# Two recurrent stages of a five-stage kernel: products on 32-row tiles, a scan over two steps at once, and a new order of the projections

## The edit

- Value spread and read-out sums use 32 rows or 32 columns of the array, four such tiles side by side in different PSUM banks or partitions; the features of a block are laid out so that this is possible (the weights are permuted to match). `vsel` and `osel` shrink from 8 to 2 matrices.
- Four mixing products read 32 rows each of one LoRA result, side by side. The LoRA product is split as xn @ w1 + sx @ (maa_x * w1), so `xx` is gone; its second half (for the gate) comes later.
- The scan works on two steps at once: 8 units of 448 columns, not 16 of 224; the last unit is split again.
- Key, value and the first decay block come first and the scan starts; receptance, gate, and the second blocks of key and value follow while it runs. Key and value of block 0 are each formed as xn @ W + part @ W. GpSimd forms two of the mixed inputs and the gate's, and the received keys.
- In stage b five key products stand ahead of the transposes, two inside the scan, and all nine value products behind it. Projection weights have their own semaphore and are loaded first.

```diff
-        xx = sb("xx", [P, KC, N])
-        part = sb("part", [P, 2, KC, N])
-        mixed = sb("mixed", [P, 2, KC, N])
+        part = [sb(f"part{j}", [P, KC, N]) for j in range(5)]
+        mixed = [sb(f"mixed{j}", [P, KC, N]) for j in range(5)]
-        w = sb("w", [P, KC, N])
+        w = sb("w", [P, KC, 2 * N])
-        state = sb("state", [P, STATES, N])
-        rs = sb("rs", [P, READ_OUTS, N])
+        state = sb("state", [P, SLOTS, 2 * N])
+        rs = sb("rs", [P, SLOTS, 2, N])
...
+                def spread_values(k, turn):
+                    pe.wait_ge(s["first_states"], SLOTS * k + 3 + turn)
+                    for q in range(P // TILE):
+                        jj = (q + turn) % 2
+                        u, i = place_of(q, jj)
+                        own = slice(TILE * q, TILE * q + TILE)
+                        to = steps_of(SCAN_AT[HS // 2 * k + u])[:, i].rearrange("p (b l) -> p b l", l=L)
+                        mm = pe.matmul(to[:, :, 1:L], vsel[own, jj], by_batch(vt[own, k])[:, :, 0:L - 1],
+                                       start=True, stop=True)
+                    return mm
+                def sum_states(k, jj):
...
+                    for q in range(P // TILE):
+                        u, i = place_of(q, jj)
+                        mm = pe.matmul(ps[TILE * q:TILE * q + TILE, Y_AT[k], 0:N], osel[:, jj],
+                                       rs[:, (HS // 2 * k + u) % SLOTS, i], start=(jj == 0), stop=(jj == 1),
+                                       skip_group_check=True)
+                    mm.then_inc(made["sum"], 1)
...
+                for k in range(KC):
+                    pe.wait_ge(used["xt"], k + 1)
+                    add_product(LORA[0], w1, xn, 0, k, k == 0, False)
+                pe.wait_ge(s["scaled_w"], KC)
+                for k in range(KC):
+                    pe.wait_ge(s["sx"], 2 * k + 2)
+                    mm = add_product(LORA[0], w1m, sx, 0, k, False, k == KC - 1)
+                mm.then_inc(made["lora"], 1)
+                pe.wait_ge(proj.loaded, proj.count)
+                add_product(KEYS_AT[0], wk, xn, 0, 0, True, False)
+                pe.wait_ge(used["lora"], 1)
+                for k in range(KC):
+                    for j in MIX[:4]:
+                        own = slice(TILE * j, TILE * j + TILE)
+                        mm = pe.matmul(bank(MIX_AT[j], N, k * N), w2[own, j, k * P:(k + 1) * P], th[own, 0],
+                                       start=True, stop=True)
...
+                project("dec1", DECAY, dw1, mixed[DEC], 0)
+                add_part("key", KEYS_AT[0], wk, KEY, 0)
+                pe.matmul(bank(DECAYS[0]), dw2[:, 0:P], hw[:], start=True, stop=True).then_inc(made["dec2"], 1)
+                add_part("val", VALS_AT[0], wv, VAL, 0)
+                pe.matmul(bank(DECAYS[1]), dw2[:, P:2 * P], hw[:], start=True, stop=True).then_inc(made["dec2"], 1)
+                first_states(0, (0, 1, 2))
+                spread_values(0, 0)
+                first_states(0, (3,))
+                spread_values(0, 1).then_inc(made["vb"], 1)
+                project("rec", RECS[0], wr, mixed[REC], 0)
+                # then: second LoRA half, val 1, gate mix, key 1, spread of block 1, rec 1, sum_states(0, 0),
+                # bonus 0, sum_states(0, 1), bonus 1, sum_states(1, 0), dev 0, gate 0 and 1, sum_states(1, 1), dev 1
...
+                def keys_times_values(u):
+                    kv = steps_of(SCAN_AT[u]).rearrange("p j (b l) -> p j b l", l=L)
+                    dve.tensor_tensor(kv, kt[:, k, :, 0:L].unsqueeze(1).to_broadcast([P, 2, CB, L]), kv, ALU.mult)
+                def scan(u):
+                    if u >= SLOTS:
+                        dve.wait_ge(s["rs"], u - SLOTS + 1)
+                    dve.tensor_tensor_scan(state[:, u % SLOTS], w[:, k], bank(SCAN_AT[u], 2 * N), 0.0, ALU.mult, ALU.add)
...
+                def read_out(u):
+                    pool.wait_ge(used["rec"], k + 1)
+                    pool.wait_ge(s["state"], u + 1)
+                    pool.tensor_tensor(rs[:, slot], rt[:, k].unsqueeze(1).to_broadcast([P, 2, N]),
+                                       state[:, slot].rearrange("p (j n) -> p j n", j=2), ALU.mult)
+                add_to_part(KEY, 1)
+                add_to_part(VAL, 2)
+                read_out(0)
+                read_out(1)
+                received_keys(0)
+                read_out(2)
+                pool.tensor_tensor(part[GATE][:], part[GATE][:], sx[:], ALU.mult).then_inc(s["pool_mixed"], 1)
+                read_out(3)
+                pool.tensor_tensor(mixed[GATE][:], part[GATE][:], xn[:], ALU.add).then_inc(s["pool_mixed"], 1)
+                read_out(4)
+                received_keys(1)
+                read_out(5)
+                read_out(6)
+                pool.tensor_tensor(rs[:, SLOTS - 1, 0], rt[:, 1], state[:, SLOTS - 1, 0:N], ALU.mult)
```

More of the change, by code:

```diff
@@ L1032 @@
 N = CB * L
-PU = min(2, CP)
-NAT = CP // PU
 HS = 8
-MIX = (1, 0, 2, 3, 4)
+GQ, GN = 4, N // 4
+LN_EPS = 1e-5
 VEC = ("ln1_w", "ln1_b", "ln2_w", "ln2_b", "maa_x", "m0", "m1", "m2", "m3", "m4", "td", "gn_w", "gn_b", "u",
        "fmk", "fmr")
[L1039 to L1059, removed]
@@ L1060 @@
-EARLY_VALUES = 9
[L1061 to L1088, removed]
@@ L1092, in rwkv @@
+Y_AT = (6, 7)
+BONUS, VAR, INV, ATT, XT2, FK, FR, FV = 4, 0, (2, 3), 6, (0, 2), (3, 1), 5, 6
+SPARE = 7
+EARLY_KEYS = ((0, 1), (1, 0), (1, 1), (2, 0), (2, 1))
+LATE_KEYS = ((3, 0), (3, 1))
+KEY_BANKS = (6, 7, 6, 7, 6)
+FLAG, LATE_KEY = 7, 1
+VALUE_BANKS = (4, 7, 4, 7, 4)
+EARLY_VALUES = 9
+VALUES_AT = {"var": (0,), "inv": (1,), "att": (2,), "xt2": (3, 4, 5), "fk": (6, 7, 8)}
+def rwkv(nc, x_nat, ident, warm, tag, st, first, proj, late, shared, to_load, keys, held, old, out=None):
     after_layer0 = keys is not None
@@ L1140, in rwkv, with turn_of_norm, keys_read @@
         kk = sb("kk", [P, KC, N + 8])
-        r_th = sb("r_th", [P, NAT, PU * E])
-        rv = sb("rv", [P, NAT, PU * E])
+        r_th = sb("r_th", [P, CP * E])
+        rv = sb("rv", [P, CP * E])
         ps = ctx.enter_context(nc.psum_tensor(f"ps_{tag}", [P, 8, 512], F32))
[L1145 to L1149, removed]
+        made = {n: sem(n + "_made") for n in
+                "xt lora mix dec1 dec2 key val rec gate vb bonus sum dev var inv att xt2 fk fr fv".split()}
+        used = {n: sem(n + "_used") for n in
+                "xt lora mix late_mix dec1 dec2 key val rec gate bonus y dev var inv att xt2 fk fr fv".split()}
+        s = {n: sem(n) for n in ("table first_states preset scaled_w bonus_in stat aggr sd r ln0 xhat1 xhat2 sx mixed state kv rs rs_last "
+                                 "sq grs ffn_in sx2 kk x2 dec_w g_th pool_mixed scaled grs_wide").split()}
         stored = None if out is None else sem("stored")
         norms = 3 if after_layer0 else 2
[L1153 to L1178, removed]
+        def turn_of_norm(n):
+            return n - 3 + norms
+        def keys_read(n, m):
+            return keys.k_read, KC * n + m + 1
         def v(k, name):
@@ L1205, in _ @@
                     rows = out.rearrange("(g r) l e -> r l g e", r=2)
[L1206 to L1212, removed]
+                    sp.wait_ge(s["x2"], 1)
@@ L1214, in _ @@
+                    for par in range(2):
+                        sp.dma_start(rows[par], x_nat[HALF * par:HALF * par + L]).then_inc(stored, 16)
+                    sp.wait_ge(stored, 16 * 2)
             @block.tensor
             def _(pe):
[L1216 to L1230, removed]
-                    for k in range(KC):
[L1232 to L1241, removed]
+                def held_clock(i, count):
+                    keep_clock(pe, bank(i, 2 * P), ident[:], w1[:, 0], count)
@@ L1399, in _, with late_values @@
-                products()
+                    mm.then_inc(made[name], 1)
+                def late_values(at):
+                    if not after_layer0:
+                        return
+                    for i in VALUES_AT[at]:
+                        u, half = divmod(i, 2)
+                        if i == 0:
+                            pe.wait_ge(used["bonus"], KC)
+                        elif u == 1:
+                            pe.wait_ge(used["dev"], KC)
+                        elif half == 0:
+                            pe.wait_ge(keys.v_read, u - 1)
+                        keys.values(pe, ps[0:ST, VALUE_BANKS[u], half * E:half * E + E], i)
@@ new lines, in deviations @@
+                def deviations(k):
+                    pe.wait_ge(used["y"], k + 1)
+                    pe.matmul(bank(Y_AT[k]), head_dev[:], yo[:, k], start=True, stop=True).then_inc(made["dev"], 1)
+                pe.wait_ge(first.loaded, first.count)
+                if after_layer0:
+                    for i, (n, m) in enumerate(EARLY_KEYS):
+                        if i >= 2:
+                            pe.wait_ge(*keys_read(*EARLY_KEYS[i - 2]))
+                        keys.keys(pe, bank(KEY_BANKS[i], SQ), n, m)
```

(106 more changed lines are left out.)

824 lines of the change are left out of this document (351 added, 473 removed).

## The computation

```python
xa = _ln(x, ln1_w, ln1_b)
sx = concatenate([state[:, 1:2] - xa[:, :1], xa[:, :-1] - xa[:, 1:]], axis=1)
xxx = tanh((xa + sx * maa_x) @ maa_w1).reshape(b, l, 5, DM)          # DM = 32
xxx = einsum('blfd,fde->blfe', xxx, maa_w2)                           # five mixing products
xm = xa[:, :, None] + sx[:, :, None] * (maa_stack + xxx)
xk, xw, xv, xr, xg = (xm[:, :, j] for j in range(5))
w = exp(-exp(time_decay + tanh(xw @ td_w1) @ td_w2))
r, k, v = xr @ Wr.T, xk @ Wk.T, xv @ Wv.T
g = silu(xg @ Wg.T)
def step(s, rkvw):
    a = k_t[..., :, None] * v_t[..., None, :]
    out = einsum('bhi,bhij->bhj', r_t, u * a + s)
    s = a + w_t[..., :, None] * s
    return (s, out)
# 56 tokens are scanned; then group norm, gate, Wo, layer norm, feed-forward
```

## The kernel as it stood

| what | us |
|---|---|
| measured, 3 runs | 419.79, 419.96, 421.69 (median 419.96) |
| profiled execution, span of the slowest core | 417.3 (cores 414.7 to 417.3) |
| PE busy / DVE busy / ACT busy / POOL busy over the span | 383.3 / 245.6 / 198.6 / 67.6 |
| stage d, 373 to 390: PE / DVE / ACT / POOL busy of 17.00 | 16.89 / 14.94 / 1.62 / 10.55 |
| stage b, 234 to 250.5: PE / DVE / ACT / POOL busy of 16.50 | 16.39 / 14.75 / 1.01 / 10.55 |
| one scan, 128x224 (L1652), and one key product (L1644) | 0.61 and 0.37 |
| granted TensorE clock, 234 to 250.5 and 373 to 390 | 0.98 and 1.00 of full speed |

### Profiler output for the unedited kernel

The page is one execution under the profiler, slowest core; times in us unless marked ns, Lnnn a source line. Parts: engine busy times, 40 slices in busy tenths (PEclk is TensorE's granted clock), DMA queues, the critical chain, the costliest instruction groups (busy, mean ns, idle before and its releaser), DMA issues. The chain is left out here.

```text
span 417.3 us, 7450 instructions; the slowest of 8 cores (414.7 to 417.3 us)
## 1 busy us (share of the span) xinstructions
PE 383.3 (92%) x2740; PEld 233.1 (56%) x2741; DVE 245.6 (59%) x551; ACT 198.6 (48%) x341; POOL 67.6 (16%) x99
## 2 busy tenths in 40 slices
PE   8879899989999999989799999879999898899993
PEld 4323334434444454433468997655666665799871
DVE  3464856777777878830554883537665302569441
ACT  2723446676677656688253201317765444240130
POOL 8231501220032000000100360100000101007100
PEclk9977779999999999999899999989999999999997
DMA  7978789247205400000199500000900000000000
GB/s 154 322 214 152 193 169 323 82 102 213 50 2 113 110 2 2 2 0 2 42 305 292 171 2 0 2 9 26 293 2 0 2 2 1 0 2 2 0 2 22
DMA packets 18118, 35.29 MB, mean 85 GB/s; under 512 B 5412, under 2 KB 10804, under 8 KB 17815
## 3 DMA queue, kind: packets, MB, share of 16 engines
q1 hardware_dynamic: 18074, 34.72, 30.6%
HBM read 29.13 MB, written 5.57 MB: 83 GB/s over the span
## 5 line engine op out<-in xcount | busy, mean ns | idle before, releaser
L917 DVE TENSOR_REDUCE part_max<-ps_a 128x1 f32<-128x500 f32 x168 | 104.2, 671 | 32.9 <-PE ps_a L769 31.4
L875 ACT ACTIVATE probs<-ps_a 128x896 f32<-128x896 f32 x96 | 82.6, 912 | 32.4 <-PE ps_a L725 32.3
L769 PE MATMUL ps_a<-ks,q 96*128 96x500 bf16 (+1 forms) x192 | 58.3, 405 | 5.5 <-issue 2.0
L725 PE MATMUL ps_a<-q,ks 99*128 99x448 bf16 x192 | 46.1, 358 | 3.0 <-ACT probs L875 2.8
L745 PE MATMUL ps_a<-probs,vp 128*32 128x224 f32 (+1 forms) x768 | 46.3, 359 | 0.2 <-ACT probs L875 0.2
L769 PEld LDWEIGHTS ps_a<-ks,q 96*128 96x128 bf16 (+1 forms) x192 | 16.1, 101 | 37.2 <-DVE part_max L917 15.0
L745 PEld LDWEIGHTS ps_a<-probs,vp 128*32 128x32 f32 (+1 forms) x768 | 20.0, 109 | 23.4 <-issue 16.2
L725 PEld LDWEIGHTS ps_a<-q,ks 99*128 99x128 bf16 x192 | 17.1, 100 | 26.9 <-issue 8.6
L2428 DVE CUSTOM_DVE_ANT_0 f_masked<-ps_c,l_mp 112x431 f32<-112x431 f32 x32 | 18.1, 604 | 13.5 <-PE ps_c L2297 12.6
L383 PE MATMUL ps_a<-ctx_t,wkv 128*128 128x500 f32 x48 | 25.7, 663 | 0.4 <-DMA ctx_t<-in_ctx_t 0.4
L2410 ACT ACTIVATE f_probs<-f_masked,f_neg_max 112x431 f32<-112x431 f32 x32 | 20.5, 645 | 3.6 <-DVE f_neg_max L2428 3.6
(11 more groups left out here) (325 smaller groups left out, 622.7 us busy)
## 6 DMA issues: line engine op xcount, KB each, us to landing
ctx_t<-in_ctx_t SPq DMA_DIRECT2D x3, 1500.0 KB, 12.0
ks<-k_scr SPq DMA_DIRECT2D x14, 281.2 KB, 5.0
k_scr<-k_piece SPq DMA_DIRECT2D x4, 562.5 KB, 4.6
kept_mlp_w<-in_mlp_w SPq DMA_DIRECT2D x2, 1024.0 KB, 9.5
ctx_t<-in_ctx_t SPq DMA_DIRECT2D x3, 500.0 KB, 7.9
l_kt<-in_mask SPq DMA_DIRECT2D x2, 750.0 KB, 10.8
k_scr<-k_piece SPq DMA_DIRECT2D x4, 375.0 KB, 6.1
l_context<-in_ctx_t SPq DMA_DIRECT2D x3, 375.0 KB, 10.3
```

What stands on the lines that cost most here:

```text
L725: mm = pe.matmul(out, ks[par][:, 2 * p + j, at], q[b][:, p, j * PW:(j + 1) * PW], start=True, stop=not with_mask)
L769: mm = pe.matmul(out, q[n][0:SROWS, half, first:last], ks[n % 2][0:SROWS, 2 * half + j, chunk(c)], start=True, stop=not with_mask)
L875: act.activation(probs[unit % PROBS][0:n].rearrange("p h j n -> p h (j n)"), ps[0:n, bank:bank + 2, 0:PW], ACT.Exp).then_inc(probs_done, 1)
L917: dve.tensor_reduce(part_max[:, i, c:c + 1], ps[:, bank, 0:SC], AX_X, ALU.max).then_inc(row_read, 1)
```

## Measured

Change in run time: +2.7%.

| what | us |
|---|---|
| changed kernel, 4 runs | 428.88, 429.58, 432.04, 432.74 (median 430.81) |
| kernel before, 4 runs on the same chip | 419.41 to 421.69 (median 419.88) |
| ratio | 1.027, 95% interval 1.023 to 1.030: slower |

What follows compares the result with a forecast made beforehand. Both recurrent stages were taken as serial chains, with GpSimd becoming the limit in the steps. From 419.96 us, 6 us off stage d and 9 us off stage b gave 405.0 us, range 400.5 to 411.0.

Steps and rivals of the forecast that it cites:

- the tails stay as they are: Outside the recurrent stages: the tails were to last as long as before, adding no term to the sum.
- The rival named beside the forecast: Recurrent stages: GpSimd 2.5 us per 448 columns, some 10 us more per stage, TensorE's clock lower; about 426 us; slower: 0.05.
- The way to the first step in the last stage: Stage d front: first mixed part at about 360.0, then 5.5 us; scan starts near 365.5, 7.5 us earlier.
- The steps of that stage: Stage d steps: last output 17.5 us after the start, 1.4 us longer than before; the stage gains 6 us.
- GpSimd as the limit: Stage d steps: read-outs of 448 columns at 1.35 us, with keys and gate operations, make about 14.5 us of GpSimd.
- The first recurrent stage: Stage b: scan starts at about 222.5 instead of 233.9; late keys and GpSimd limit cost 2 us; gain 9 us.

## Review

### Why the prediction was wrong

It foresaw 405.0 us (400.5 to 411.0), faster with a chance of 0.93. The kernel took 430.8, against 419.9 before.

**The main cause: TensorE runs stage c, the attention stage between the two recurrent ones, which the change doesn't touch, at half clock on one or two cores.** Behind the run-time branch of stage c, between dense 128-row projections and the first attention scores, TensorE is idle for 0.63 us on all eight cores of the kernel before. In the changed kernel's first profile it is idle for 1.8 to 2.1 us on three of eight. On core 7, idle for 2.08 us, the granted clock went to 0.50 at 271.7 us and stayed there for 47.80 us with TensorE busy throughout; that core ended at 427.1 us and the others at 404.2 to 408.1. With nothing but such a wait (1.85 us) put into the kernel before, exactly one core fell behind in 5 of 12 executions, to 440 to 444 us, with the same 47.80 us at 0.50. The unaltered kernel before had cores behind in 3 of 32 executions, each time two neighbours and never one alone; the changed kernel had one or two behind in 6 of 10. With eight dense products behind the same wait none of five executions had one (423.7 to 424.9 us), and with them in the changed kernel none of eight (413.4 to 414.8 us).

- *The step that failed: the sum had no term outside the two recurrent stages ("the tails stay as they are").* All the rest of the kernel was taken to last as long as before. It didn't: the stage between them got a late start on some cores. The price, 21 to 24 us on a core in the first four executions, is larger than all that the change takes away, and since the time is that of the slowest core, one of eight is enough.
- *The rival named beside the forecast* (426 us, GpSimd taking 2.5 us for 448 columns and TensorE waiting at its lower clock inside the recurrent stages) came near the time by the wrong way. GpSimd took 1.13 us. TensorE did fall to its lower clock inside the recurrent stages, but that cost far less than 10 us a stage: the steps of the first one took 20.2 to 20.3 us on the five cores whose clock fell near their end and 18.6 on the three others. The rest of the slowest core's loss, 22.0 us, lies in a stage with other products.
- *The way to the first step in the last stage: 7.5 us earlier was foreseen (7.7 by its own times, 373.2 and 365.5), 6.6 came* (14.4 us from the layer norm's statistics, from 21.0). The first mixed part came 1.4 us earlier and not 0.7. But from it to the first step it takes 7.3 us and not the 5.5 estimated: VectorE waits 3.06 us there for the first spread. Decay, parts, keys, values and spread still follow one another. The direction held.
- *The steps of that stage: 17.5 us were foreseen, 19.1 to 20.4 came* (16.1 before). GpSimd as the limit was wrong: a read-out of 448 columns takes 1.13 us, below the 1.35 estimated, and on core 7 GpSimd holds 0.7 of the 20 us in the chain of work that ended last. The waits of TensorE that end on it, on core 3, are 0.96 us for a read-out and 2.17 us for the received keys. The longest waits are for TensorE, whose products of the next block, receptance and gate now stand in the steps' way: the fifth unit waits 2.28 us for the spread of the second block, and the last output 3.46 us for a sum, which is queued behind eight gate products. These take 3.05 us at half clock; in the first recurrent stage of the same core they take 1.68 at full clock. From the end of the last scan to the end of the last output it is 4.4 us (371.7 to 376.2 on core 3), where it was 1.9 (386.9 to 388.8). Work that was moved from the front into the steps is paid there in part: the stage gains some 3 us and not 6.
- *The first recurrent stage: a gain of 9 us was foreseen, 5 to 7 came.* The front got 9.2 us shorter (20.5 from 29.7 on core 3), where the forecast start meant 11.4. The steps got 2.1 to 4.2 us longer, for a forecast 2 us; 1.6 us of that is the clock, on the cores where it fell.
- *Where no core is behind, the changed kernel is faster*, at 411.2 us against 419.4 before on the same chip (ratio 0.979, interval 0.977 to 0.982). That is 6 us short of the forecast 405, by the two stages above. Thirty-two-row tiles did what was expected: eight mixing products (sixteen instructions) take 1.04 us, where four (eight instructions) took 1.78.

What stays open: why TensorE starts late behind the branch. On the cores with the long wait two 16,384-byte loads of its instructions are in flight at once, at 265.7 and 265.8 us on core 7; the change reorders and shortens TensorE's code ahead of the branch. In all profiles of kernels with the change each of the seven waits of 1.7 us or more named "issue" came with two such loads at once, but seven other cores with two at once waited only 0.63 to 1.33 us, so this alone doesn't make the wait. The Trainium skill, page "Runtime: NRT & Kernel Launch", section "Instruction fetch mechanics", says that instructions are fetched in 16 KiB blocks and that a taken branch whose target lies outside the current window of two blocks waits for a load. The traces agree on the size and on a wait named "issue"; but 42 instructions put ahead of the branch, so that it stood where it had in its block, left two loads at once on two of eight cores and a wait of 1.73 us on one. Where the code lies isn't shown to be the cause, and the timing of the first load is not explained. Open too is which of the cores with a long wait keeps its clock. Of eight held back for 1.80 to 1.85 us in the kernel before one lost it, and over all executions 5 of 96 cores; in the changed kernel 9 of 80 fell behind, though only 4 of 16 profiled cores waited that long. A core with a wait of 2.24 us kept its clock. So a wait is shown to bring the fall about, and something that isn't shown makes it more likely in the changed kernel. And that dense products behind a wait of full length save the clock rests on none of five executions against five of twelve, which chance alone would give about once in eight times; in the changed kernel they are effective (none of eight against six of ten), but the waits were shorter there, 1.09 us at most.

### What to carry to other kernels

When TensorE goes from dense products to many small tiles, look at the wait that lies just on the border: there a wait of 2 us cost one core more than 20, and the time of a program on eight cores is that of the unlucky one. Read every core's span and granted clock, over several executions, before judging a change by its slowest core's page. Eight dense products at that border cost the changed kernel some 3 us and kept every core from falling behind in eight executions, which left it 1.2 to 1.3% faster than before. And work moved from ahead of a serial loop into it is free only if the engine that does it has gaps where the loop doesn't wait for it.

### What the hardware showed that was not expected

- TensorE held 0.50 of its clock for 47.80 us while its record was busy for all of them. It ended at 319.5 us on core 7, with a run of 16 small transposes of 112 rows (3.23 us), and at the same transposes in the kernel before with the wait put in. In the kernel before, the clock of every core also fell for 3.4 us near the start of stage c, at 270 to 274 us, about the end of a wait of 2.7 to 2.8 us, and came back among the dense 128-row products that follow (core 0 below). That the products behind a fall decide how long it lasts fits both, but no run shows it apart from the rest. The Trainium skill, page "TensorE: Matmul & The Clock Gate", Part 1, tells of a gate between 1.2 and 2.4 GHz that lowers the clock of an idle array and gives it back to a busy one. Both levels and the 3.4 us falls agree; the 47.80 us stretch, with PE busy for 47.80, doesn't follow from busy time in the record alone.

```profile
273.19 1.11 PE L2565 MATMUL ps_c<-ident,x_nat 128*128 128x128 f32 x4 [2.82 <-PEq L1187]
...
272.90:276.30 3.40, 3.11 (x10) 2.71 (x11) 0.00 (x0) 0.71 (x2) 0.61 (x2) 0.50 0.06 14
```

- The same page, section "Seeing it yourself", warns that trace events of the gate are unreliable, and says that the gate was seen stuck, at a quarter of its clock, for over 50 us. Here the level is a half. The durations bear the record out: the same four score products take 0.98 us outside the stretch and 1.78 within it.
- GpSimd reads out 448 columns in 1.13 us where 224 took 0.66, less than twice as long.
